# A two-layer attention and mixture-of-experts kernel: expert rows stored to rows of their own, and the score subtraction divided between engines

## The chip, the cores and the metric

One core of one Trainium2 chip. The metric is the device time of one execution in microseconds. Several runs give a median; one further execution was profiled, and its trace is what the rows below come from.

## The reference

8192 tokens (32 batches of 256) of 128 features pass through two layers. Layer 0 is an additive-score attention and a feed-forward part with 4-bit quantised operands. Layer 1, in which the change lies:

```
xn = layernorm(x)
q, k, v = xn @ Wqkv.T + b                       # 16 heads of 8
scores = q k^T / sqrt(8) * exp(-|decay| |i - j|)
attn_out = softmax(scores) v @ out_w.T + out_b
logits = xn @ wg.T + bg; the two largest of 8 experts, softmaxed over both
ffn_out = sum of w_e * ((silu(xn @ Wgate[e].T) * (xn @ Wup[e].T)) @ Wdown[e].T)
x = x + attn_out + ffn_out
```

The decay depends on the distance within a batch; all numbers are float32.

## The kernel before

`x` lies in SBUF throughout as 64 tiles of 128 tokens. Layer 0 runs up to about 530 us. A routing block (L932 to L1125) normalises `x` into `y`, computes logits, and on VectorE, one instruction after another, each token's two experts, weights `w1` and `w2`, and the row in each expert's region of the DRAM tensor `x_rows` to which it goes (`slot1`, `slot2`), a table of the row and the weight columns of each tile of 128 expert rows, and (L1118 to L1125) the rows `back1` and `back2` at which the results will lie.

The last block (from L1255) does attention for all 32 batches and the experts beside it. Every engine has a program of its own, written out by hand and tied to the others by semaphores. A batch is a pass through 16 slots, one per head. In slot `s` TensorE multiplies q and k (L1391); VectorE multiplies by the decay and takes row maxima, in two halves of 128x256 (L1619); the maxima are subtracted, again in two halves; TensorE transposes the result two slots later (`turn`, L1352); ScalarE takes the exponential (L1460). `SLOT_OPS` (L1141) puts further steps into most slots, which share one PSUM bank (`misc`) and so follow one another: the next batch's transposed input and its q, k and v (`nT`, `qk`, `v`), the product with v (`pv`, L1360), its transposition and normalisation (`oT`, L1375, L1576, L1578), and the projection (`aT`, L1377, and `pr`, L1379), whose sum VectorE takes at L1585.

q and k are split into three bfloat16 parts, ScalarE and VectorE in turns (`split_a`, `rest_a`, `split_b`, `rest_b`, slots 2 to 5). When the last part is there SyncE writes them to DRAM (L1265) and, once that has landed, reads them back in 12 transfers in the stacked form that L1391 takes (L1270): the *restacking*. TensorE begins batch n+1 only when it has landed.

Batches come in three kinds (`batches`, L1220). The first `FREE` = 5 have no expert work: ScalarE does both halves of the subtraction (L1467), and GpSimd stores the rows of `y` to `x_rows` by 128 indirect stores, one per token tile and expert choice, and 8 for padding rows (L1692, L1695). Then `MB` = 23 tile batches, with `TPB` = 6 expert tiles each, placed by `TILE_OPS` (L1144): `gu` (L1329, gate and up products), ScalarE's tanh, VectorE's `hidden` (L1547, L1549), `hT` (L1334, transposes), ScalarE's copy, and `yx` (L1339, the down product, and L1343, the transpose of a later tile's rows into the same bank). VectorE copies both out together (`yx_copy`, L1555); SyncE stores the results to `y_rows` (L1259), and GpSimd loads the next rows (L1249) and does both halves of the subtraction (L1672). In the `LAST` = 4 gather batches ScalarE subtracts again, GpSimd fetches each token's two result rows by indirect loads (L1716, 128 in all, seven buffers a side), VectorE adds them with their weights (`combine`, L1529 to L1537), and SyncE stores `out` in four parts and a fifth at the very end (L1292).

The block begins with four memsets of the stacked operands on GpSimd (L1688), ahead of its indirect stores; VectorE begins with `va` and the copy L1541 (`norm_next`).

## Time and profile before

| | |
|---|---|
| median of 3 runs | 1953.91 us (1953.1 to 1955.56) |
| profiled execution, its own time | 1954.75 us |
| its span, first to last instruction | 1952.9 us |
| TensorE, busy share of the span | 75% |
| VectorE | 69% |
| GpSimd | 50% |
| ScalarE | 45% |
| first score product of the first batch | 664.2 us |
| tile batches | 826.3 to 1773.5 us |

Lines of groups name the line, the engine and operation, the output and inputs, their shapes and the count; behind the first bar stand the busy time and the mean nanoseconds of one, behind the second the idle time of the engine just before them and what ended it. Timeline lines begin with start and duration in us, and end with the idle time before them in brackets. PE is TensorE, PEld its weight loads, DVE VectorE, ACT ScalarE, POOL GpSimd and SPq SyncE's queue. The span is 1.85 us shorter than the execution's own time.

### The profile page before, as it was taken

The numbers are of one execution on the slowest core, as the hardware profiler recorded it, in microseconds if no ns is written. First come the engines' busy times: TensorE is split into PE (matmuls) and PEld (weight loads), VectorE is DVE, ScalarE is ACT, GpSimd is POOL, SyncE is SP. The second block draws the span as 40 slices with busy tenths as digits, with TensorE's granted clock in tenths as the row PEclk, the third lists the DMA queues.
The fourth block names the chain that finished last, engine by engine and source line by source line (L and its number), as shares of the span: only waits on it lengthen the run. The fifth ranks groups of instructions, "written<-read, shape, count | busy, mean of one in ns | idle before, by whom it ended". The sixth has DMA issues, their size and how long they took to land.

```text
span 1952.9 us, 39264 instructions
## 1 busy us (share of the span) xinstructions
PE 1472.4 (75%) x9869; PEld 1049.2 (54%) x9870; DVE 1340.8 (69%) x4228; ACT 879.3 (45%) x1801; POOL 981.6 (50%) x1373
## 2 busy tenths in 40 slices
PE   2547466656672377599999999999999999997664
PEld 1436344444472245366666666666666666665443
DVE  7889799999847355366666666666666666665665
ACT  1431342424231378544444454444444444445664
POOL 1433366666600777644444444444444444446776
PEclk9778787878755699899999999999999999998877
DMA  3000000000030344322332223322223322234454
GB/s 107 0 0 0 1 0 0 0 0 0 1 139 0 79 89 94 76 42 50 53 53 45 44 40 55 53 47 46 40 52 52 51 46 42 48 52 68 102 111 97
DMA packets 105270, 91.44 MB, mean 47 GB/s; under 512 B 13392, under 2 KB 92048, under 8 KB 104832
## 3 DMA queue, kind: packets, MB, share of 16 engines
q1 hardware_dynamic: 92192, 64.15, 19.0%
q0 software_dynamic: 13024, 26.70, 5.2%
q8 instruction: 19, 0.31, 0.1%
q14 instruction: 35, 0.29, 0.1%
HBM read 55.60 MB, written 35.19 MB: 46 GB/s over the span
## 4 chain that ended last, share of the span: by engine, by line
PE 38%; POOL 9%; DVE 8%; issue 8%; DMA 3%; DVEq 1%; ACT 0%; POOLq 0%; ACTq 0%
PE bank L1329 13%; POOL moe_x_rows L1692 6%; PE bank L1352 5%; PE bank L1360 5%; PE bank L1339 5%; PE bank L1391 4%; PE bank L1334 3%; DVE sc L1619 3%; DMA wum<-moe_y_rows,back 2%; DVE hh L1547 2%; POOL wgm L1716 1%; DVE qk L1514 1%; POOL wum L1716 1%; PE bank L1319 1%; PE bank L1379 1%
## 5 line engine op out<-in xcount | busy, mean ns | idle before, releaser
L1619 DVE CUSTOM_DVE_ANT_0 sc<-bank,decay 128x256 f32<-128x256 f32 x1024 | 392.3, 421 | 381.9 <-PE bank L1391 365.6
L1672 POOL TENSOR_SCALAR sc<-sc,rmx 128x256 f32<-128x256 f32 x736 | 358.8, 498 | 452.0 <-DVE rmx L1619 449.1
L1460 ACT ACTIVATE pt<-bank 128x512 f32<-128x512 f32 x512 | 304.3, 594 | 246.0 <-PE bank L1352 231.6
L1352 PE MATMUL bank<-ident,sc 128*128 128x128 f32 x2048 | 321.7, 280 | 12.7 <-ACT sc L1467 12.5
L1352 PEld LDWEIGHTS bank<-ident,sc 128*128 128x128 f32 x2048 | 247.4, 144 | 32.4 <-ACT sc L1467 24.4
L1391 PE MATMUL bank<-kst,qst 96*128 96x256 bf16 x1024 | 203.2, 280 | 39.0 <-DMA kst<-qk_parts 34.7
L836 PE MATMUL bank<-wgu,f_xqT 128*128 128x352 f32 x256 | 116.3, 614 | 86.0 <-DVE f_hq L655 85.5
L1391 PEld LDWEIGHTS bank<-kst,qst 96*128 96x128 bf16 x1024 | 98.3, 100 | 148.3 <-issue 107.9
L1451 ACT ACTIVATE hh<-bank 128x512 f32<-128x512 f32 x138 | 82.7, 599 | 208.4 <-PE bank L1329 208.4
L1360 PE MATMUL bank<-pt,va 128*32 128x256 f32 x2048 | 143.6, 400 | 39.7 <-DVE qk L1514 26.4
L1329 PE MATMUL bank<-wgm,yx 128*128 x276 | 151.7, 631 | 15.3 <-DVE yx L1555 6.2
L1467 ACT ACTIVATE sc<-sc,rmx 128x256 f32<-128x256 f32 x288 | 130.1, 500 | 72.6 <-DVE rmx L1619 71.2
L1339 PE MATMUL bank<-wdm,hT 128*128 x1104 | 149.8, 279 | 0.0
L1692 POOL DMA_INDIRECT moe_x_rows<-y,slot x128 | 125.9, 983 | 41.7 <-issue 41.7
L1329 PE MATMUL bank<-wum,yx 128*128 x276 | 141.4, 594 | 0.0
L1339 PEld LDWEIGHTS bank<-wdm,hT 128*128 128x128 f32 x1104 | 133.9, 191 | 11.8 <-issue 9.5
L836 PEld LDWEIGHTS bank<-wgu,f_xqT 128*128 128x128 f32 x256 | 62.2, 255 | 123.7 <-issue 109.9
L1249 POOL DMA_DIRECT2D xr<-moe_x_rows x143 | 82.7, 578 | 62.3 <-issue 60.4
L783 ACT ACTIVATE f_sg<-bank 128x704 f32<-128x704 f32 x32 | 24.3, 758 | 194.4 <-PE bank L836 194.4
L1360 PEld LDWEIGHTS bank<-pt,va 128*32 128x32 f32 x2048 | 55.3, 112 | 88.3 <-ACT pt L1460 29.2
L1549 DVE SCALAR_TENSOR_TENSOR hh<-hh,bank 128x512 f32<-128x512 f32 x138 | 94.8, 687 | 4.8
L1547 DVE SCALAR_TENSOR_TENSOR hh<-hh,bank 128x512 f32<-128x512 f32 x138 | 94.2, 683 | 0.0
(257 smaller groups left out, 2759.5 us busy)
## 6 DMA issues: line engine op xcount, KB each, us to landing
qk_parts<-qkp SPq DMA_DIRECT2D x33, 384.0 KB
qst<-qk_parts SPq DMA_DIRECT2D x198, 64.0 KB
kst<-qk_parts SPq DMA_DIRECT2D x198, 64.0 KB
xr<-moe_x_rows POOLq DMA_DIRECT2D x143, 64.0 KB, 2.1
...
wum<-in_w_up_t_dram SPq DMA_DIRECT2D x1, 2048.0 KB, 14.9
```

The source lines that it names most:

```text
L836: mm = pe.matmul(bank[2 * g + k][:, 0:FI], xqT[j][:, k * P:(k + 1) * P], wgu[:, g * FI:(g + 1) * FI], start=True, stop=True)
L1329: mm = pe.matmul(b[:, :], yx[(i - 2) % TPB][:, D:2 * D], w[:, bass.ds(col, HID)], start=True, stop=True)
L1339: mm = pe.matmul(G_BANK[:, 0:D], hT[:, c * P:(c + 1) * P], wdm[:, bass.ds(col + c * D, D)], start=(c == 0), stop=(c == HC - 1))
L1352: mm = pe.transpose(T_BANK[u % 2][:, c * S + i * P:c * S + (i + 1) * P], sc[u % 4][:, i * S + c * P:i * S + (c + 1) * P], ident[:, :])
L1360: mm = pe.matmul(misc[i * VW:(i + 1) * VW, 0:S], va[j][:, (c * H1 + g * HG + i) * VW:(c * H1 + g * HG + i + 1) * VW], pt[(g % 2) * HG + i] ...
L1391: mm = pe.matmul(S_BANK[s % 2][:, i * S:(i + 1) * S], qst[j][:, s * S + i * P:s * S + (i + 1) * P], kst[j][:, s * S:(s + 1) * S], start=Tr ...
L1460: act.activation(pt[u % (2 * HG)][:, :], T_BANK[u % 2][:, :], ACT.Exp, scale=-1.0).then_inc(exped, 1)
L1467: ins = act.activation(sc[s % 4][:, i * S:(i + 1) * S], sc[s % 4][:, i * S:(i + 1) * S], ACT.Identity, scale=-1.0, bias=rmx[:, q:q + 1])
L1547: dve.scalar_tensor_tensor(hh[:, :], hh[:, :], 1.0, g_bank(i, j)[:, :], ALU.add, ALU.mult).then_inc(h_half, 1)
L1619: ins = dve.tensor_tensor_reduce(sc[s % 4][:, i * S:(i + 1) * S], S_BANK[s % 2][:, i * S:(i + 1) * S], decay[:, i * S:(i + 1) * S], 1.0, - ...
L1672: ins = pool.tensor_scalar(sc[s % 4][:, i * S:(i + 1) * S], sc[s % 4][:, i * S:(i + 1) * S], -1.0, rmx[:, q:q + 1], ALU.mult, ALU.add)
L1692: pool.indirect_dma_start(x_rows[:, :], bass.IndirectOffsetOnAxis(ap=s[:, t:t + 1], axis=0), y[:, t * D:(t + 1) * D], None).then_inc(scatt ...
```

## The change

Rows of `x_rows` become 130 floats: 128 features, the row of a new DRAM tensor `slot_rows` that this token's result for this choice belongs to, and the token's weight for it. The columns are filled in `y` for the first choice, and switched by GpSimd for the second when all 64 stores of the first have landed. In a tile batch ScalarE copies the transposed rows (`xT`) and the results times the weight (`yw`) out of PSUM, two instructions for the one of VectorE. GpSimd stores `yw` by an indirect store whose offsets are the column in `xr`; SyncE loads the next rows into six buffers, when that store has landed. At the end SyncE loads `slot_rows` in 16 transfers of 512 KB, into the space of the gate and up weights and of `y`, and VectorE adds them to `x` in 16 additions of 1024 columns, fourteen in slots of the last two batches. The gathers, `back1`, `back2` and `y_rows` are gone. `LAST` is 2, so `FREE` is 7.

Of the subtraction's halves, the first starts after the first maximum, on ScalarE in the first seven batches and on GpSimd in all others; the second is VectorE's in every batch, right behind the maxima. The operand memsets move to VectorE and ScalarE.

```diff
-        y = sb("y", [P, (NT + 4) * D])
+        RW = D + 2
+        y = sb("y", [P, (NT + 4) * RW])
...
-        LAST = (NB - MB) // 4 * 2
+        LAST = 2
...
-        x_rows = nc.dram_tensor("moe_x_rows", [DUMMY + P, D], F32).ap()
-        y_rows = nc.dram_tensor("moe_y_rows", [TPB * MB * P, D], F32).ap()
+        SPARE = TT - 2 * NT
+        x_rows = nc.dram_tensor("moe_x_rows", [DUMMY + SPARE * P, RW], F32).ap()
+        y_tiles = y[:, :].rearrange("p (t w) -> p t w", w=RW)
+        SUMS = P * NT
+        slot_rows = nc.dram_tensor("moe_slot_rows", [2 * SUMS + (SPARE + NE) * P, D], F32).ap()
...
-                then(dve.tensor_tensor(w2[:, :], w2[:, :], w1[:, :], ALU.mult))
+                then(dve.tensor_tensor(w2[:, :], w2[:, :], w1[:, :], ALU.mult),
+                     dve.tensor_copy(y_tiles[:, 0:NT, D + 1], w1[:, :]))
...
-
-                then(dve.tensor_tensor(cnt[:, :], src[:, :], tl[:, :], ALU.subtract))
-                then(dve.tensor_scalar(cnt[:, :], cnt[:, :], float(P), None, ALU.mult))
-                then(dve.tensor_tensor(cnt[:, :], cnt[:, :], ebase[:, :], ALU.subtract))
-                then(dve.tensor_tensor(by_e(rows[:, :]), by_e(rows[:, :]), over_t(cnt[:, :]), ALU.add))
-                for oh, slot in ((oh1, back1), (oh2, back2)):
-                    then(dve.tensor_tensor(oh[:, :], oh[:, :], rows[:, :], ALU.mult))
-                    then(dve.tensor_reduce(slotf[:, :], by_e(oh[:, :]), X, ALU.add))
-                    then(dve.tensor_copy(slot[:, :], slotf[:, :]))
...
+        assert 4 * CW == NE * HID
+        rows1 = [(wgm if c < 4 else wum)[:, c % 4 * CW:(c % 4 + 1) * CW] for c in range(8)]
+        rows2 = [y[:, c * CW:(c + 1) * CW] for c in range(8)]
+        rows1_in, rows2_in = [sem(f"m_rows1_in{c}") for c in range(8)], [sem(f"m_rows2_in{c}") for c in range(8)]
+        rows1_added, rows2_added, out_done = sem("m_rows1_added"), sem("m_rows2_added"), sem("out_done")
+        ADD_AT = {}
+        for c, at_slot in enumerate((7, 9, 11, 13, 15, 17, 19)):
+            ADD_AT[at_slot] = (1, c)
+        for c, at_slot in enumerate((21, 23, 25, 27, 29, 30, 31)):
+            ADD_AT[at_slot] = (2, c)
...
-            if unroll:
-                for n in range(NB - LAST, NB):
-                    body(n, n % 2, GATHER)
-            else:
-                with eng.Fori(0, LAST // 2) as it:
-                    for j in range(2):
-                        body(it * 2 + NB - LAST + j, j, GATHER)
+            for n in range(NB - LAST, NB):
+                body(n, n % 2, LAST_ONES)
...
-                            sp.wait_ge(yx_copied, t + 3)
+                            sp.wait_ge(y_out[i], (n - FREE) * 16 + 16)
                             sp.sem_inc(sp_passed, 1)
-                            store_rows(i, t)
...
+                            load_rows(sp, i, t + NX)
+
+                def first_loads():
+                    sp.wait_ge(scattered, (2 * NT + NE) * 16)
+                    for i in range(NX):
+                        load_rows(sp, i, i)
+
+                def load_slot_rows():
+                    for i in range(TPB):
+                        sp.wait_ge(y_out[i], MB * 16)
+                    sp.wait_ge(n_copied, NB)
+                    for k, rows, landed in ((0, rows1, rows1_in), (1, rows2, rows2_in)):
+                        by_p = slot_rows[k * SUMS:(k + 1) * SUMS, :].rearrange("(p t) d -> p (t d)", p=P)
+                        for c in range(8):
+                            sp.dma_start(rows[c], by_p[:, c * CW:(c + 1) * CW]).then_inc(landed[c], 16)
+
+                def store_out(c):
+                    sp.wait_ge(rows2_added, c + 1)
+                    sp.dma_start(out[c * CT * P:(c + 1) * CT * P, :].rearrange("(t p) d -> p t d", p=P),
+                                 x[:, c * CT * D:(c + 1) * CT * D].rearrange("p (t d) -> p t d", d=D)).then_inc(out_done, 16)
...
                 sp.wait_ge(stack_zeroed, 4)
                 stack(0, 0)
-                batches(sp, body, lambda: None, lambda: None, unroll=True)
-                store_out(NT - 2 * LAST, NT)
-                sp.wait_ge(out_done, (LAST + 1) * 16)
-                for i in range(TPB):
-                    sp.wait_ge(y_out[i], MB * 16 + 16)
+                batches(sp, body, first_loads, load_slot_rows)
+                for c in range(8):
+                    store_out(c)
...
-                        pe.wait_ge(yx_copied, t + 1)
+                        pe.wait_ge(xT_copied, t + 1)
+                        pe.wait_ge(y_weighted, t + 1)
                         for b, w in ((G_BANK, wgm), (U_BANK, wum)):
-                            mm = pe.matmul(b[:, :], yx[(i - 2) % TPB][:, D:2 * D], w[:, bass.ds(col, HID)], start=True, stop=True)
+                            mm = pe.matmul(b[:, :], xT[i % NY][:, :], w[:, bass.ds(col, HID)], start=True, stop=True)
                         mm.then_inc(gu_full, 1)
...
-                    pe.wait_ge(subbed, n * UNITS + s - LAG + 1 + EARLY)
                     pe.wait_ge(exped, n * UNITS + s - LAG - 1 + EARLY)
                     for i in range(QT):
+                        pe.wait_ge(subbed[i], n * UNITS + s - LAG + 1 + EARLY)
...
                 def subtract(n, s):
 
-                    act.wait_ge(scored_max, n * UNITS + s + 1 + EARLY)
-                    for i in range(QT):
-                        q = (s % 4) * QT + i
-                        ins = act.activation(sc[s % 4][:, i * S:(i + 1) * S], sc[s % 4][:, i * S:(i + 1) * S],
-                                             ACT.Identity, scale=-1.0, bias=rmx[:, q:q + 1])
-                    ins.then_inc(subbed, 1)
+                    act.wait_ge(max_first, n * UNITS + s + 1)
+                    q = (s % 4) * QT
+                    act.activation(sc[s % 4][:, 0:S], sc[s % 4][:, 0:S], ACT.Identity, scale=-1.0,
+                                   bias=rmx[:, q:q + 1]).then_inc(subbed[0], 1)
+
+                def rows_out(n, i):
+
+                    t = tile(n, i)
+                    act.wait_ge(yx_full, t + 3)
+                    act.activation(xT[(i + 2) % NY][:, :], g_bank(i, 0)[:, D:2 * D], ACT.Copy).then_inc(xT_copied, 1)
+                    k = n if i >= NY else n - 1
+                    if not (isinstance(k, int) and k < FREE):
+                        act.wait_ge(y_out[(i - NY) % TPB], (k - FREE) * 16 + 16)
+                    act.activation(yw[i % NY][:, :], g_bank(i, 0)[:, 0:D], ACT.Copy,
+                                   scale=xr[i][:, D + 1:D + 2]).then_inc(y_weighted, 1)
...
+                        if kind == FIRST:
                             subtract(n, s)
...
+                for st in kst:
+                    act.activation(st[:, :].bitcast(F32), zero_tile[0:KZ, 0:1].broadcast_to((KZ, H1 * S // 2)),
+                                   ACT.Copy).then_inc(stack_zeroed, 1)
...
-                def combine(t, place, count):
-
-                    dve.wait_ge(gathered[place], count)
+                def add_slot_rows(k, c):
+                    v = x[:, c * CW:(c + 1) * CW]
+                    if k == 1:
+                        dve.wait_ge(rows1_in[c], 16)
+                        dve.tensor_tensor(v, v, rows1[c], ALU.add).then_inc(rows1_added, 1)
...
+                        dve.wait_ge(rows2_in[c], 16)
+                        dve.wait_ge(rows1_added, c + 1)
+                        dve.tensor_tensor(v, v, rows2[c], ALU.add).then_inc(rows2_added, 1)
+
+                def subtract(n, s):
+                    dve.wait_ge(scored_max, n * UNITS + s + 1 + EARLY)
                     dve.sem_inc(dve_passed, 1)
-                    v = x[:, bass.ds(t * D, D)]
-                    dve.scalar_tensor_tensor(v, g1[place], w1[:, bass.ds(t, 1)], v, ALU.mult, ALU.add).then_inc(added1, 1)
-                    dve.wait_ge(added1, t + 1)
-                    dve.sem_inc(dve_passed, 1)
-                    dve.scalar_tensor_tensor(v, g2[place], w2[:, bass.ds(t, 1)], v, ALU.mult, ALU.add).then_inc(added2, 1)
+                    q = (s % 4) * QT + 1
+                    dve.tensor_scalar(sc[s % 4][:, S:2 * S], sc[s % 4][:, S:2 * S], -1.0, rmx[:, q:q + 1], ALU.mult,
+                                      ALU.add).then_inc(subbed[1], 1)
 
...
-                def yx_copy(n, i, j):
-
-                    dve.wait_ge(yx_full, tile(n, i) + 3)
-                    dve.wait_ge(y_out[i], (n - FREE) * 16 + 16)
-                    dve.tensor_copy(yx[i][:, :], g_bank(i, j)[:, 0:2 * D]).then_inc(yx_copied, 1)
...
-                        ins.then_inc(scored_max, 1)
+                            ins.then_inc((max_first, scored_max)[i], 1)
+                        subtract(n, s)
                         if tiles:
                             for op, i in TILE_OPS.get(s - 1, []):
                                 if op == "gu":
                                     hidden(n, i, j)
-                        if kind == GATHER and s >= UNITS - GPB:
-                            k = s - (UNITS - GPB)
-                            combine((n - NB + LAST) * GPB + k, k % GB, (n - NB + LAST) * 64 + (k // GB + 1) * 32)
+                        if kind == LAST_ONES and (n - NB + LAST) * UNITS + s in ADD_AT:
+                            add_slot_rows(*ADD_AT[(n - NB + LAST) * UNITS + s])
...
                 norm_next(0)
+                for st in qst:
+                    dve.memset(st[:, :].bitcast(U32), 0).then_inc(stack_zeroed, 1)
...
-                for t in range(NT - 2 * LAST, NT):
-                    combine(t, t % GB, (t // GB + 1) * 32)
+                add_slot_rows(1, 7)
+                add_slot_rows(2, 7)
...
+                def body(n, kind):
+                    for s in range(UNITS):
+                        pool.wait_ge(max_first, n * UNITS + s + 1)
+                        pool.sem_inc(pool_passed, 1)
+                        q = (s % 4) * QT
+                        pool.tensor_scalar(sc[s % 4][:, 0:S], sc[s % 4][:, 0:S], -1.0, rmx[:, q:q + 1], ALU.mult,
+                                           ALU.add).then_inc(subbed[0], 1)
+                        if kind == MOE:
+                            for op, i in TILE_OPS.get((s - 2) % UNITS, []):
+                                if op == "yx" and (s >= 2 or not (isinstance(n, int) and n == FREE)):
+                                    rows_home(n if s >= 2 else n - 1, i)
...
+                def rows_home(n, i):
+
+                    pool.wait_ge(y_weighted, tile(n, i) + 3)
                     pool.sem_inc(pool_passed, 1)
-                    load_rows(pool, (i + 2) % NX, tile(n, i) + 2 + NX)
-
-                for st in (*qst, *kst):
-                    pool.memset(st[:, :].bitcast(U32), 0).then_inc(stack_zeroed, 1)
-
+                    pool.indirect_dma_start(slot_rows[:, :], bass.IndirectOffsetOnAxis(ap=xr[i][:, D:D + 1].bitcast(U32), axis=0),
+                                            yw[i % NY][:, :], None).then_inc(y_out[i], 16)
+
...
+                pool.iota(row_id2[:, :], [[1, NT]], base=SUMS, channel_multiplier=NT).then_inc(id2_made, 1)
+                pool.iota(pad_id[:, :], [[P, NE]], base=2 * SUMS, channel_multiplier=1).then_inc(id2_made, 1)
+                for v in pad_rows:
+                    pool.memset(v, 0.0).then_inc(id2_made, 1)
                 for t in range(NT):
-                    for s in (slot1, slot2):
-                        pool.indirect_dma_start(x_rows[:, :], bass.IndirectOffsetOnAxis(ap=s[:, t:t + 1], axis=0),
-                                                y[:, t * D:(t + 1) * D], None).then_inc(scattered, 16)
+                    scatter(t, slot1)
+                pool.wait_ge(scattered, NT * 16)
+                pool.wait_ge(id2_made, NE + 2)
+                for e in range(NE):
+                    pool.tensor_copy(pad_rows[e][:, D:D + 1].bitcast(I32), pad_id[:, e:e + 1]).then_inc(switched, 1)
+                pool.tensor_copy(y_tiles[:, 0:NT, D].bitcast(I32), row_id2[:, :]).then_inc(switched, 1)
+                pool.tensor_copy(y_tiles[:, 0:NT, D + 1], w2[:, :]).then_inc(switched, 1)
+                pool.wait_ge(switched, NE + 2)
+                for t in range(NT):
+                    scatter(t, slot2)
                 for e in range(NE):
                     pool.indirect_dma_start(x_rows[:, :], bass.IndirectOffsetOnAxis(ap=padrow_i[:, e:e + 1], axis=0),
-                                            zero_tile, None).then_inc(scattered, 16)
...
-                for t in range(NT):
-                    if t >= GB:
-                        pool.wait_ge(added2, t - GB + 1)
-                    for g, s in ((g1, back1), (g2, back2)):
-                        pool.indirect_dma_start(g[t % GB], None, y_rows[:, :],
-                                                bass.IndirectOffsetOnAxis(ap=s[:, t:t + 1], axis=0)).then_inc(gathered[t % GB], 16)
+                        body(it * 2 + FREE + 1 + j, MOE)
+                rows_home(NB - LAST - 1, TPB - 1)
+                for n in range(NB - LAST, NB):
+                    body(n, LAST_ONES)
 
```

## Rows read from the trace of the kernel before

**Rows 1.** The stage of tile batches: us, busy us (count) by engine, PEclk, DMA share, GB/s

```profile
826.20:1773.50 947.30, 895.58 (x6580) 634.33 (x6579) 610.07 (x2254) 462.21 (x828) 438.00 (x873) 1.00 0.29 48
```

**Rows 2.** Timeline, TensorE, first score product of batches 0, 3, 4, 5, 28, 31

```profile
664.23 0.40 PE L1391 MATMUL bank<-kst,qst 96*128 96x256 bf16 x1 [20.32 <-DMA kst<-qk_parts]
...
754.86 0.28 PE L1391 MATMUL bank<-kst,qst 96*128 96x256 bf16 x1 [3.19 <-DMA kst<-qk_parts]
...
785.46 0.28 PE L1391 MATMUL bank<-kst,qst 96*128 96x256 bf16 x1 [3.06 <-DMA kst<-qk_parts]
...
826.25 0.42 PE L1391 MATMUL bank<-kst,qst 96*128 96x256 bf16 x1
...
1773.46 0.27 PE L1391 MATMUL bank<-kst,qst 96*128 96x256 bf16 x1
...
1896.02 0.42 PE L1391 MATMUL bank<-kst,qst 96*128 96x256 bf16 x1
```

**Rows 3.** Timeline, SyncE's queue, the q/k transfer ahead of two restackings

```profile
768.07 0.35 SPq L1265 DMA_DIRECT2D qk_parts<-qkp  x1
...
1377.93 0.33 SPq L1265 DMA_DIRECT2D qk_parts<-qkp  x1
```

**Rows 4.** Timeline, weight loads, the first transpose of expert rows

```profile
824.81 0.18 PEld L1413 LDWEIGHTS bank<-ident,xr 128*128 128x128 f32 x1 [11.92 <-DMA xr<-moe_x_rows]
```

**Rows 5.** Timeline of all engines, slots 1 and 2 of a tile batch

```profile
1366.59 0.68 DVE L1547 SCALAR_TENSOR_TENSOR hh<-hh,bank 128x512 f32<-128x512 f32 x1
...
1366.88 0.94 POOL L1672 TENSOR_SCALAR sc<-sc,rmx 128x256 f32<-128x256 f32 x2 [1.55 <-DVE rmx L1619]
...
1368.74 1.07 PE L1360 MATMUL bank<-pt,va 128*32 128x256 f32 x16 [1.10 <-DVE qk L1514]
```

**Rows 6.** Timeline, TensorE, later in the same batch

```profile
1376.20 0.44 PE L1377 MATMUL bank<-ident,at 128*128 128x128 f32 x2 [0.43 <-DVE at L1578]
...
1395.84 1.12 PE L1329 MATMUL bank<-wgm,yx 128*128 x2 [0.29 <-DVE yx L1555]
...
1399.21 0.27 PE L1343 MATMUL bank<-ident,xr 128*128 128x128 f32 x1
```

**Rows 7.** Timeline, VectorE, from L1119 to the last L1125

```profile
629.96 0.17 DVE L1119 TENSOR_SCALAR cnt<-cnt 128x8 f32<-128x8 f32 x1
...
634.22 0.20 DVE L1125 CAST back<-slotf 128x64 uint32<-128x64 f32 x1
```

**Rows 8.** The copy L1541: durations ns min/median/max; its first instance in the timeline

```profile
L1541 DVE COPY nin<-y x34: 285/290/1743, 636.9 to 1917.0; 128x256 f32 x30, 128x256 f32<-128x256 f32 x4
...
636.86 1.74 DVE L1541 COPY nin<-y 128x256 f32<-128x256 f32 x1
```

**Rows 9.** Groups by form: busy us, mean ns, idle before

```profile
L1467 ACT ACTIVATE sc<-sc,rmx 128x256 f32<-128x256 f32 x288 | 130.1, 500 | 72.6 <-DVE rmx L1619 71.2
...
L1046 DVE TENSOR_SCALAR dist<-dist,dd 128x512 f32<-128x512 f32 x1 | 0.5, 486 | 0.0
...
L440 DVE TENSOR_SCALAR dg<-ident,mx 128x128 f32<-128x128 f32 x2 | 0.5, 284 | 0.0
...
L1105 DVE TENSOR_TENSOR past<-ctA,tno 128x1152 f32<-128x1152 f32 x1 | 1.4, 1357 | 0.0
```

**Rows 10.** Timeline, VectorE, the end of the last batch

```profile
1932.35 0.35 DVE L1537 SCALAR_TENSOR_TENSOR x<-wum,w,x 128x128 f32 x1 [0.22 <-DVE x L1534]
...
1933.33 0.08 DVE L1619 DVE_READ_ACCUMULATOR2_ANT rmx<- 128x1 f32 x1
...
1943.01 0.35 DVE L1534 SCALAR_TENSOR_TENSOR x<-wgm,w,x 128x128 f32<-128x128 f32 x1 [0.19 <-DVE x L1585]
...
1948.84 0.35 DVE L1537 SCALAR_TENSOR_TENSOR x<-wum,w,x 128x128 f32<-128x128 f32 x1
```

**Rows 11.** Landing of the row stores L1259 on SyncE's queue

```profile
DMA to landing us min/median/max: 1.5/4.1/10.8
```

**Rows 12.** Landing of the three weight loads L942

```profile
DMA to landing us min/median/max: 9.3/14.9/18.0
```

164 lines of the change are left out of this document (73 added, 91 removed).

## The prediction, written before the change was run

> **What bounds the kernel now.** I read the busy times of the long middle stage first, 23 batches with six expert tiles each [rows 1]: TensorE is busy 895.6 of 947.3 us, at the full clock. So a gain has to come from the five batches ahead of it and the four behind, and whatever makes TensorE wait in the middle counts 23 times.
>
> The first score product of a batch dates it [rows 2] (32 such rows). Batches 0 to 3 take 121.2/4 = 30.3 us each, the tile batches 947.2/23 = 41.2, the four gather batches with the tail 179.4.
>
> Next, what ends the waits. Batch 4 begins when its q/k operands have landed, 17.4 us after SyncE issued the transfer that starts their restacking; TensorE had waited 3.06 us [rows 2, 3]. A short batch is thus (time to that issue, here 13.2 us) + 17.4, whatever the engines do after. Behind batch 4 TensorE waits 11.92 us for expert rows [rows 4], since GpSimd's 136 indirect stores must have landed before.
>
> In a tile batch every wait of TensorE hangs on one short chain [rows 5] (the batch from 1362.2): maxima on VectorE up to 1366.67, `hidden` at once (1366.59), then the q/k copy L1514, and TensorE, which sat 1.10 us for it, goes on at 1368.74. Twice more: 0.43 us for L1578, and 0.29 us for the copy L1555 [rows 6]. VectorE is idle over a third of this stage [rows 1], but not in these chains.
>
> **The change, part by part**, against the profiled execution (span 1952.9, time 1954.75; the median of the runs is 1953.9, so 0.8 lower).
>
> *Routing.* The steps from L1119 to the last L1125 go [rows 7]: 4.5 us, with L1118 4.7, all serial on VectorE. One added copy stands beside another. The first normalised copy (L1541, 0.29 us) took 1.74 beside GpSimd's memset [rows 8]; the four memsets move to VectorE and ScalarE, where they fit before the q/k copy. TensorE's start is gated by ScalarE's own two fills, so I take 0.4 of the 1.45. Together **-5.1**.
>
> *Short batches.* Seven of them in place of five. The wait of 11.9 us goes: the stores had landed by 824 [rows 4], begin 5 us earlier now, have 12 small operations and one landing more (some 8 us), and batch 7 begins near 877. What is late next there is the restacking, as in every short batch. ScalarE now subtracts one half (0.45 to 0.50 us less a slot [rows 9]) and VectorE the other.
>
> The price of VectorE's half, called d: a `tensor_scalar` with a per-partition operand took 486 ns for 512 columns and 284 for 128 [rows 9]; between them, 256 columns cost 0.35. In front of it stands a wait on VectorE's own result with a semaphore increment. Its nearest row is L1534 to L1537: 0.22 us idle in a loop [rows 10]. Without the step the next operation starts with the accumulator read. So d = 0.22 + 0.35 = 0.57; the ends are 0.35 (no idle time) and 0.79 (blocked, rival D).
>
> Up to the issue of the transfer three such steps enter (slots 3 to 5) and two of ScalarE's halves leave: 3 x 0.57 - 2 x 0.45 = +0.8; ends -0.2 and +1.7. A short batch takes 31.1. From the first score product to the first tile batch: 7 x 31.1 + 0.6 for the two transposes = 218.3 instead of 162.0: **+56.3**. Where VectorE's step delays GpSimd's stores, that is covered by 45 us of slack.
>
> *Tile batches.* TensorE's matmuls are the same. Six copies L1555 leave VectorE and become two ScalarE operations each; ScalarE is half idle [rows 1], so the product behind the 0.29 us wait no longer waits, and another such place gives 0.08. GpSimd loses half of its subtraction and gets six indirect stores; it is 46% busy, and needed only two slots later. The loads of expert rows go to SyncE's queue, behind the restacking: a store there landed after up to 10.8 us, others after 1.5 [rows 11], so I let a load wait for the restacking's end. The transfer ahead of it is issued 15.7 us into the batch [rows 3] (the same batch), its end is 17.4 later, and with 1.2 us of shift a row has landed by 34.5 to 36; the first one is wanted by L1343 at 37.0 [rows 6], 38 with the shifts. It fits by 2 us.
>
> But d enters VectorE's chain in each slot. Following rows 5: maxima, **d**, `hidden`, q/k copy, so TensorE waits 1.10 + 0.57. At L1377 again +0.57. At the transposes before the 0.29 us wait +0.57 - 0.29 = +0.3. Two places that had slack of 0.4 give +0.15 and +0.2 (the ninth slot's transposes after the residual add; the next batch's first transposes). With the 0.08 back: +1.7 at d = 0.57, +1.3 at 0.50. I take 1.5, x 23 = **+34.5**; ends 0 and 2.9 a batch.
>
> *The end.* After the last tile batch come two batches. Its last indirect store lands near 4 us into batch 30 (1 us of issue, 2 to 3 of landing); then SyncE issues 16 loads of 512 KB, 8.4 MB, on the queue that the restacking for batch 31 also uses. Three loads of 2 MB landed 9.3 to 18.0 us after issue [rows 12]: 6.3 MB in 18.9 us from the first issue (0.95 before the third), 1.5 of it latency as in the shortest landings of rows 11. 8.4 MB then need 21 to 25 us and end 28 to 31 us into the batch. The q/k transfer, issued near 13, stands behind them, and the restacking takes about 15 more: batch 31 begins 46 us after batch 30, not 31. This new wait is the largest thing that the change adds in one place.
>
> Batch 31: VectorE's maxima and halves 16 x (0.77 + 0.57) = 21.4, the other steps 5.7, eight of the additions of 1024 columns at 1.22 (from 1.36 for 1152 [rows 9]) 9.8, and 1 of starting: 37.9 to the last maximum (37.4 before). From there to the end it was 19.5, with eight pairs of weighted additions in it (1943.0 to 1949.2) [rows 10]; these 6.2 leave and two additions (2.6) come: 15.9. Together 46 + 37.9 + 15.9 = 99.8 instead of 179.4: **-79.6**. The 30 us of waiting cover five additions and most of the loads; without them the additions would cost 6 more.
>
> Sum: -5.1 + 56.3 + 34.5 - 79.6 = +6.1 on 1954.75 is 1960.9, and 1960 against the median: slower by 0.3%. About 0.2% is what a measurement of this kernel can tell from no change.
>
> **A rule weighed.** A copy that took 0.29 us at the median took 1.74 while GpSimd filled a tile [rows 8]. So the two engines can hold each other up. GpSimd starts 0.21 us after the maxima and takes 0.47 a half [rows 5]: its half ends 0.43 + 0.21 + 0.47 = 1.11 into the slot, VectorE's at 0.77 + 0.57 = 1.34. If only the last end counts, this costs nothing, and so my sum has it.
> The Trainium skill ("SBUF — State Buffer", Who interferes with whom) says that a `tensor_scalar` in its two-port mode and a GpSimd operation exclude each other for a whole instruction, the later one waiting. By that rule the halves, which overlap in each slot, would run one after the other, and the time is that of rival D.
>
> **Rivals.**
> A. *VectorE's half is hidden.* Its idle third swallows it, TensorE catches up between the chains, a tile batch costs 41.2 to 41.9. For it: VectorE idles over 1 us before most maxima. Against it: those gaps end with TensorE's score product, so they don't move ahead. Time 1926 to 1944. This is the case on the other side: below 1.06 us more a batch the kernel is faster by 0.2%.
> B. *The bulk loads don't hold the restacking* (the queues share the engines packet by packet, or the loads are quicker): batch 31 begins at 31 to 35, time 1945 or less. Against it: stores behind the restacking landed only when it was over [rows 11].
> C. *Rows or stores come late in tile batches.* The store of tile 0 is issued about 20 us into the batch, inside the restacking; a transfer in such company took up to 10.8 us [rows 11], so it lands by 31, and ScalarE wants its buffer at 33. If it is 1 us late each time, so is the next product: +23, 1983.
> D. *The two halves exclude each other*, VectorE's doing all its work after GpSimd's end and 0.1 of release: it ends at 1.56 in place of 1.34, d = 0.79, and with three to four places a batch +0.7 x 23 = +16: 1975.
> E. *The scatter still ends late.* It would have to be 45 us later; I give it nothing. That the change does nothing is excluded by the batch counts.
>
> **Chances.** The forecast's own case (1948 to 1970) 0.40, of it 0.29 slower and 0.11 the same; A 0.22 and B 0.12 faster; C 0.12 and D 0.08 slower; 0.06 for offsetting errors, the same. Faster 0.34, same 0.17, slower 0.49. The range 1936 to 1978 holds the forecast's case, B and D, over half of A and a little of C: 8 in 10.
>
> **What would show it.** First score products of batch 0 near 659, batch 7 near 877, batch 30 near 1859, batch 31 46 us later with TensorE waiting for the q/k operands over 10 us. In a tile batch of 42.5 to 43 us: 1.6 to 1.7 us before L1360's products, 0.9 to 1.0 before those of L1377, VectorE's new step 0.35 us with 0.2 idle before it, no wait for expert rows. The prediction is wrong if the tile batches stay at 41.2 (A) or pass 44 (C, D), or if batch 31 follows after 31 to 35 us (B).

## The result, and the profile after

| | time, us | ratio to before (95%) |
|---|---|---|
| before | 1954.47 median of 4 runs (1953.1 to 1955.56) | |
| after | 2062.18 median of 4 runs (2058.99 to 2068.2) | 1.0555 (1.0529 to 1.0581) |
| forecast | 1960, range 1936 to 1978 | |

The change makes the kernel 5.5% slower. The direction is the forecast's, the size is not: 108 us in place of 6. The profiled execution of after has a span of 2059.1 us and a time of 2060.87.

First the timeline, TensorE's first score product of batches 0, 7, 30 and 31 (start, duration, idle time before it), answering to [rows 2]:

```profile
659.32 0.61 PE L1416 MATMUL bank<-kst,qst 96*128 96x256 bf16 x2 [19.17 <-DMA kst<-qk_parts]
...
878.88 0.64 PE L1416 MATMUL bank<-kst,qst 96*128 96x256 bf16 x2
...
1963.62 0.38 PE L1416 MATMUL bank<-kst,qst 96*128 96x256 bf16 x2
...
2011.77 0.61 PE L1416 MATMUL bank<-kst,qst 96*128 96x256 bf16 x2 [20.04 <-DMA kst<-qk_parts]
```

Batch 0 begins at 659.3 (forecast 659), batch 7 at 878.9 (877). Then come 23 tile batches in 1084.7 us, 47.2 each, where the forecast had 42.7. Batch 31 follows batch 30 after 48.1 us (46), and the end comes 95.5 us after the start of batch 30 (99.8). Against the terms of the sum, the tile batches took 137.5 us more than before where it had 34.5: 103.0 us of the miss lie there. Elsewhere are only 0.2 (the start), 1.2 (the short batches) and -4.3 (the end), 100.1 in all. With 1960.9 that gives the 2060.9 measured to within 0.1.

Next the stage of tile batches by windows (the columns of [rows 1]), the whole stage and then three stretches around the start of batch 18:

```profile
879.20:1963.80 1084.60, 935.40 (x6580) 646.67 (x6579) 687.88 (x2482) 535.99 (x1103) 312.99 (x504) 0.97 0.27 42
1394.70:1398.40 3.70, 0.05 (x1) 0.00 (x0) 0.43 (x2) 0.60 (x1) 0.43 (x1) 1.00 0.09 25
1398.40:1405.20 6.80, 6.33 (x14) 3.48 (x15) 2.20 (x11) 1.53 (x3) 0.95 (x2) 0.50 0.04 10
1405.20:1493.00 87.80, 75.75 (x559) 53.12 (x557) 57.19 (x205) 45.12 (x94) 26.45 (x42) 1.00 0.28 45
```

TensorE has the same 6580 products as in [rows 1] but 39.8 us more busy time, and its granted clock is 0.97. The second row is a hole of 3.7 us in which nearly nothing runs. In the third TensorE works at a granted clock of 0.50 (1.2 GHz) for 6.8 us, so it does there the work of 3.4 us. In the fourth it is back at 2.4 GHz. The timeline of all engines shows the hole's end:

```profile
1394.15 0.60 PE L1377 MATMUL bank<-ident,sc 128*128 128x128 f32 x4
...
1394.79 0.60 ACT L1485 ACTIVATE pt<-bank 128x512 f32<-128x512 f32 x1
1397.87 0.21 DVE L1616 RECIPROCAL rz<-bank 128x8 f32<-128x8 f32 x1 [3.93 <-issue]
1398.12 0.23 DVE L1618 TENSOR_TENSOR at<-bank,rz 128x64 f32<-128x64 f32 x1
...
1398.47 0.69 PE L1336 MATMUL bank<-ident,nin 128*128 128x128 f32 x2 [3.72 <-DVE at L1618]
```

VectorE starts its next instruction 3.93 us late, and the view names "issue": it waited for nothing that the profile shows. Everybody else waits for VectorE. The hole stands at every second tile batch, where VectorE's loop of two batches jumps back. TensorE's waits from 1200 to 1600 (us in total, times, longest):

```profile
PE bank L1336 <- DVE at L1618: 18.1, 5, 3.7
PE bank L1354 <- issue: 17.0, 41, 0.7
PE bank L1385 <- DVE qk L1559: 10.9, 8, 1.6
PE bank L1402 <- DVE at L1618: 8.0, 8, 1.1
PE bank L1359 <- DVE hh L1600: 4.4, 8, 0.6
```

The first line is the hole. The second (L1354, the gate products; before, it was L1329) is 2.0 us a batch, where before it was 0.5. The third and fourth (L1360 and L1377 in [rows 5, 6]) are what the forecast had: 1.6 (0.6 to 1.2 in the batch behind a hole), and 0.93 to 1.09. The fifth is new. From the page, the queue that fetches instructions, and VectorE's new step:

```profile
q14 instruction: 87, 0.71, 0.2%
...
L1585 DVE TENSOR_SCALAR sc<-sc,rmx 128x256 f32<-128x256 f32 x512 | 182.7, 357 | 77.6 <-DVE rmx L1654 29.3
```

Before, that queue had 35 packets (all of 8 KB) in the whole run and none between 946 and 1780 us. Now it has 87, five in each pass of two tile batches.

### The profile page after: what moved, and what is told of

Same layout as the page of the kernel before. It is cut to its first block, busy times and chain, and to the rows that moved or that the text cites. A ratio compares the mean times of both kernels' runs of the same rounds, so it can differ in the third digit from the quotient of the medians.

```text
span 2059.1 us, 39140 instructions
## 1 busy us (share of the span) xinstructions
PE 1505.8 (73%) x9869; PEld 1063.1 (52%) x9870; DVE 1439.7 (70%) x4480; ACT 894.1 (43%) x1905; POOL 741.9 (36%) x924
## 4 chain that ended last, share of the span: by engine, by line
PE 37%; DVE 13%; issue 11%; DMA 5%; SPq 2%; DVEq 1%; ACT 0%; POOL 0%; POOLq 0%; ACTq 0%
PE bank L1354 14%; PE bank L1377 5%; DVE sc L1654 4%; PE bank L1385 4%; PE bank L1416 4%; PE bank L1359 3%; PE bank L1364 3%; DMA kst<-qk_parts 3%; DVE hh L1598 3%; DMA qk_parts<-qkp 2%; SPq L1285 1%; DVE hh L1600 1%; DVE qk L1559 1%; DVE sc L1585 1%; PE bank L1339 1%
## 5 line engine op out<-in xcount | busy, mean ns | idle before, releaser
L1707 POOL TENSOR_SCALAR sc<-sc,rmx 128x256 f32<-128x256 f32 x400 | 190.4, 476 | 854.6 <-DVE rmx L1654 852.9
L1377 PE MATMUL bank<-ident,sc 128*128 128x128 f32 x2048 | 323.1, 281 | 2.3 <-POOL sc L1707 1.7
L1377 PEld LDWEIGHTS bank<-ident,sc 128*128 128x128 f32 x2048 | 249.9, 145 | 17.2 <-issue 4.3
L1585 DVE TENSOR_SCALAR sc<-sc,rmx 128x256 f32<-128x256 f32 x512 | 182.7, 357 | 77.6 <-DVE rmx L1654 29.3
L1354 PE MATMUL bank<-wgm,xT 128*128 x276 | 164.2, 678 | 46.1 <-issue 46.1
L1385 PE MATMUL bank<-pt,va 128*32 128x256 f32 x2048 | 138.6, 388 | 35.3 <-DVE qk L1559 31.5
L1718 POOL DMA_INDIRECT moe_slot_rows<-yw,xr x138 | 139.9, 1014 | 46.7 <-issue 43.8
L1354 PE MATMUL bank<-wum,xT 128*128 x276 | 149.9, 626 | 0.0
L1600 DVE SCALAR_TENSOR_TENSOR hh<-hh,bank 128x512 f32<-128x512 f32 x138 | 94.8, 687 | 4.8
L1359 PE MATMUL bank<-ident,hh 128*128 128x128 f32 x552 | 88.0, 282 | 12.7 <-DVE hh L1600 12.7
L1480 ACT ACTIVATE hT<-bank 128x512 f32<-128x512 f32 x138 | 82.4, 597 | 33.9 <-PE bank L1359 32.7
```

The costliest lines, as they stand in the source:

```text
L1354: mm = pe.matmul(b[:, :], xT[i % NY][:, :], w[:, bass.ds(col, HID)], start=True, stop=True)
L1359: mm = pe.transpose(G_BANK[:, c * P:(c + 1) * P], hh[:, c * P:(c + 1) * P], ident[:, :])
L1377: mm = pe.transpose(T_BANK[u % 2][:, c * S + i * P:c * S + (i + 1) * P], sc[u % 4][:, i * S + c * P:i * S + (c + 1) * P], ident[:, :])
L1385: mm = pe.matmul(misc[i * VW:(i + 1) * VW, 0:S], va[j][:, (c * H1 + g * HG + i) * VW:(c * H1 + g * HG + i + 1) * VW], pt[(g % 2) * HG + i] ...
L1585: dve.tensor_scalar(sc[s % 4][:, S:2 * S], sc[s % 4][:, S:2 * S], -1.0, rmx[:, q:q + 1], ALU.mult, ALU.add).then_inc(subbed[1], 1)
L1707: pool.tensor_scalar(sc[s % 4][:, 0:S], sc[s % 4][:, 0:S], -1.0, rmx[:, q:q + 1], ALU.mult, ALU.add).then_inc(subbed[0], 1)
```

## The experiments

Two things looked new: VectorE's loop seemed to be fetched again in each pass, and TensorE waited in more places than three. VectorE's instruction stream can be counted. The first instruction of its loop of tile batches is number 1136 before and 1251 after, its length 327 and 369. In each pass two packets come at the jump and three more when VectorE has done some 7, 133 and 245 instructions of it. With stretches of 128 instructions (an assumption here, weighed in part 7) that begin some 48 off the count, the loop before lies over three, the loop after over four, by 4 instructions.

**1. Moving the loops, not touching them.** Instructions that only count up a semaphore that nobody reads, ahead of the first batch and between the short and the tile batches.

```diff
+                for _ in range(96):
+                    dve.sem_inc(dve_passed, 1)
                 dve.sem_inc(scored_max, EARLY)
...
-                batches(dve, body, lambda: None, lambda: None)
+                batches(dve, body, lambda: [dve.sem_inc(dve_passed, 1) for _ in range(20)], lambda: None)
```

> The kernel after the change with 96 instructions that only count up a semaphore put ahead of VectorE's batches and 20 more ahead of its loop of tile batches; the loops themselves are untouched. In the trace of the changed kernel every second tile batch ends in a hole of 3.7 us in which VectorE has nothing to wait for but its own instructions, 5 packets of 8 KB on the instruction queue fall into each pass of the loop (none in the kernel before), and TensorE then runs at half clock for 6.2 us. Counted by VectorE's instructions the packets stand 128 apart, and the loop of 369 instructions lies over four such stretches, by 4 instructions; the added ones move it so that it lies within three. Theory (where the code lies): the instruction packets leave the loop, each pass loses 3.7 us and the half clock behind it (about 3.1), over 11 passes 70 to 75 us, some 8 us more in the short batches whose loop is also moved within three stretches, against up to 5 us for the added instructions: 1980 to 1995 us. Rival (the hole is a wait for data, such as the store of a tile's rows or the restacked q and k): holes and packets stay, 2062 to 2068 us.

Measured 2007.39 us (2003.43 to 2007.63), ratio to before 1.0263 (1.0245 to 1.028): 55 less. The tile batches are all 44.4 to 44.9 us long. The gain is less than the expected 70 to 75 and the time outside the expected range: the tile batches went from 1084.7 to 1027.6 us, 57 less (10 jumps back, not 11, at 5.7 us each), the short batches only from 219.6 to 217.3, and the first maximum moved from 660.1 to 667.3.

The control has 32 in place of the 20:

> As the run before in the list, with 32 added instructions ahead of the loop of tile batches in place of 20, so that this loop again lies over four stretches of 128 while the loop of the short batches stays within three. Theory (where the code lies): the holes of 3.7 us at every second tile batch are back, with 5 instruction packets a pass, the short batches stay without: 70 to 75 us above that run, 2052 to 2065 us. Rival (the added instructions helped by their number or by shifting VectorE against the others): as that run, within 5 us.

Measured 2068.82 us (2068.3 to 2075.44), 1.0593 (1.0571 to 1.0615). Twelve idle instructions, put into VectorE's program alone, cost 61.4 us, 57.4 of them in the tile batches. So the packets of this queue that come and go with them are VectorE's. VectorE's longest wait for nothing, from 900 to 1750:

```profile
DVE rz L1616 <- issue: 30.1, 8, 3.9
```

The instruction queue in its page:

```profile
q14 instruction: 78, 0.64, 0.1%
```

and in the page of e1_code_fits, where the loop holds:

```profile
q14 instruction: 28, 0.23, 0.0%
```

The other way round, in the kernel before:

```diff
                 def first_tiles():
+                    for _ in range(60):
+                        dve.sem_inc(dve_passed, 1)
```

> The kernel before the change with 60 instructions that only count up a semaphore ahead of VectorE's loop of tile batches and nothing else. That loop has 327 instructions and lies within three stretches of 128; moved by 60 it lies over four. Theory (where the code lies): the same holes appear in the kernel before: 11 passes at 6 to 7 us each, 2015 to 2030 us, with instruction packets in every pass. Rival (a loop that short is never fetched again, what counts is that the changed one is longer; or the hole is of the change's own waits): 1954 to 1960 us.

Measured 1983.81 us (1979.35 to 1983.96), 1.0141 (1.0124 to 1.0158), 29 us slower. The theory holds, its size not. The packets are there (35 in the whole run before), and VectorE's hole is shorter (from 900 to 1750):

```profile
q14 instruction: 85, 0.70, 0.1%
...
DVE rz L1578 <- issue: 24.9, 10, 2.6
```

**2. VectorE's half back to GpSimd in the tile batches**, code within three stretches (90 idle instructions ahead of the batches in place of 96 and 20).

```diff
-                        subtract(n, s)
+                        if not tiles:
+                            subtract(n, s)
...
+                            pool.wait_ge(scored_max, n * UNITS + s + 1 + EARLY)
+                            pool.sem_inc(pool_passed, 1)
+                            pool.tensor_scalar(sc[s % 4][:, S:2 * S], sc[s % 4][:, S:2 * S], -1.0, rmx[:, q + 1:q + 2], ALU.mult,
+                                               ALU.add).then_inc(subbed[1], 1)
```

> The kernel after the change, both VectorE loops within three stretches of 128 (90 added instructions ahead of the batches), and GpSimd takes both halves of the subtraction in the tile batches, so that VectorE's chain there has no subtraction. Theory (VectorE's longer chain is behind the longer waits for qk, at and hh: 64 us in all in the changed kernel where the kernel before has 34): those waits fall back to about 1.0 and 0.4 us and none, some 25 to 30 us less than the first run of this list: 1955 to 1968 us. Rival (what is left of the miss is ScalarE's two copies of the rows, 46 us of waits ahead of the first product with the gate weights): within 8 us of that run.

Measured 1944.5 us (1942.64 to 1947.12), 0.995 (0.9933 to 0.9966): 62.9 less than e1_code_fits, twice what I expected, and below the kernel before. A tile batch takes 41.8 us, 2.9 less. The waits for qk and at are 1.1 and 0.4 again, the one for the hidden rows is gone, and the gate products wait 11.5 us from 1200 to 1600 where e1_code_fits has 18.5.

**3. The half alone, in the kernel before.** GpSimd keeps the first half, which here starts behind both maxima; no counting instruction ahead of VectorE's; 88 idle instructions ahead of the loop (not shown).

```diff
                         ins.then_inc(scored_max, 1)
                         if tiles:
+                            dve.wait_ge(scored_max, n * UNITS + s + 1 + EARLY)
+                            dve.tensor_scalar(sc[s % 4][:, S:2 * S], sc[s % 4][:, S:2 * S], -1.0, rmx[:, q:q + 1], ALU.mult,
+                                              ALU.add).then_inc(subbed[1], 1)
```

> The kernel before the change with one part of the change alone: VectorE takes the second half of the subtraction in the tile batches, GpSimd the first. VectorE's loop of tile batches, now 365 instructions, is moved within three stretches of 128 by 88 added ones ahead of it. The prediction on record priced this part at 1.5 us a tile batch (35 us over 23), by three places of 0.5 us. Theory (it costs more, since every wait of TensorE for VectorE or for what follows from it grows by the half's 0.5 us, the gate products' too): 2.2 to 3 us a tile batch, 50 to 70 us: 2005 to 2025 us. Rival (the sum on record): 1985 to 1995 us.

Measured 2011.34 us (2009.81 to 2011.61), 1.0294 (1.0278 to 1.031): 57.5 us more with this part, 54 of them in the tile batches. One takes 43.5 us, 2.3 more. TensorE's waits from 1200 to 1600:

```profile
PE bank L1361 <- DVE qk L1516: 13.3, 9, 1.5
PE bank L1330 <- issue: 9.3, 18, 0.6
PE bank L1378 <- DVE at L1583: 7.3, 9, 0.8
PE bank L1335 <- DVE hh L1551: 4.5, 10, 0.5
PE bank L1330 <- DVE yx L1557: 2.9, 10, 0.3
```

Where the kernel before waits 1.1 for qk and 0.43 for at [rows 5, 6], this one waits 1.5 and 0.8. Each of the nine batches has 0.5 for the hidden rows, which was not there, and 1.3 in all ahead of the gate products ((9.3 + 2.9)/9.2), where it was 0.5.

**4. Its place in the slot.** The half behind the two `hidden` operations, otherwise e1_code_fits:

```diff
-                        subtract(n, s)
+                        if not tiles:
+                            subtract(n, s)
                         if tiles:
...
                                     hidden(n, i, j)
+                            subtract(n, s)
```

> The run e1_code_fits (2007.4 us) with VectorE's half of the subtraction moved behind the two hidden operations of its slot in the tile batches; the half stays on VectorE. There a tile batch waits 1.6 us for qk, 0.93 for at, 0.55 once for the hidden rows and 1.9 in all ahead of the gate products, against 1.1, 0.43, none and 1.1 with GpSimd subtracting both halves. Theory (what the half costs is VectorE's 0.5 us ahead of whatever TensorE waits for next, place by place): the wait for the hidden rows goes, those for qk and at stay, and a tile batch becomes 0.5 to 1.2 us shorter: 1980 to 1996 us. Rival (the cost is that VectorE has too much to do as a whole in a slot): the waits move to the next slot and the time stays within 5 us of 2007.

Measured 1977.25 us (1974.67 to 1981.47), 1.0112 (1.0095 to 1.0128): 30 less. A tile batch takes 43.3 us. The wait for the hidden rows is gone, those for at fell to 0.7, those for qk stayed 1.5 to 1.6. So 1.4 of the 2.9 us were its place, if not more: where it stands behind `hidden`, VectorE's half lies beside GpSimd's indirect store (1.01 us) in 35 of 148 slots from 1200 to 1600, and takes 518 to 543 ns there in place of 353.

And e1_code_fits without the counting instruction between wait and subtraction (and with 50 idle instructions ahead of the loop of tile batches in place of 96 and 20):

```diff
                     dve.wait_ge(scored_max, n * UNITS + s + 1 + EARLY)
-                    dve.sem_inc(dve_passed, 1)
```

> The kernel after the change without the instruction that VectorE issues between its wait for its own maximum and its half of the subtraction (it only counts up a semaphore), so that the subtraction waits itself; and 50 such instructions ahead of the loop of tile batches. The loops are 301 and 337 instructions long and lie within three stretches of 128. With the counting instruction VectorE idles 0.15 us ahead of the 0.35 us half (e1_code_fits), without it 0.035 (g3_before_with_half), where the half cost 2.3 us a tile batch against 2.9 between e3_pool_takes_both and e1_code_fits. Theory (VectorE's half costs its length, idle time and all, at every place where TensorE waits for VectorE): each place falls from 0.50 to 0.39 us, a tile batch from 44.7 to 44.1 us, 12 to 15 us in all: 1992 to 1997 us against 2007.4 of e1_code_fits. Rival (g3's lower cost is from the rest of the kernel before, as its copies on VectorE): 2003 to 2008 us. With the code over four stretches it would be 2050 or more.

Measured 1992.13 us (1989.75 to 1994.61), 1.019 (1.0173 to 1.0207). The time is the theory's, its reason is not: a tile batch fell only from 44.7 to 44.4 us, 5.7 us over 23, and the other 9 come from the missing 96 instructions (first maximum at 658.0 in place of 667.3). The waits stand where they stood. The two halves in the timeline, first in e1_code_fits, then here, show why:

```profile
1219.10 0.47 POOL L1709 TENSOR_SCALAR sc<-sc,rmx 128x256 f32<-128x256 f32 x1 [1.05 <-DVE rmx L1654]
1219.37 0.35 DVE L1585 TENSOR_SCALAR sc<-sc,rmx 128x256 f32<-128x256 f32 x1 [0.15 <-DVE rmx L1654]
...
1218.19 0.48 POOL L1708 TENSOR_SCALAR sc<-sc,rmx 128x256 f32<-128x256 f32 x1 [3.13 <-DVE rmx L1653]
1218.37 0.45 DVE L1584 TENSOR_SCALAR sc<-sc,rmx 128x256 f32<-128x256 f32 x1
```

Without the counting instruction VectorE's half begins 0.11 us sooner (0.036 us idle in place of 0.15), nearer to GpSimd's, and takes 455 ns in place of 353 on average of all 144 from 1200 to 1600. It ends 0.15 us behind GpSimd's, as it ended 0.16 behind it before. What the idle time gave, the length took back: d is 0.49 in place of 0.50, not the 0.39 that was expected. The 0.25 us that a tile batch did gain is more than that explains, and stays open.

**5. ScalarE's two copies.** One activation over both parts in place of a copy and a weighted copy; GpSimd weights from it ahead of its store. On top of e3_pool_takes_both:

```diff
-                    act.activation(xT[(i + 2) % NY][:, :], g_bank(i, 0)[:, D:2 * D], ACT.Copy).then_inc(xT_copied, 1)
...
-                    act.activation(yw[i % NY][:, :], g_bank(i, 0)[:, 0:D], ACT.Copy,
-                                   scale=xr[i][:, D + 1:D + 2]).then_inc(y_weighted, 1)
+                    act.activation(xy[i % NY][:, :], g_bank(i, 0)[:, 0:2 * D], ACT.Copy).then_inc(xT_copied, 1)
...
+                    pool.tensor_scalar(yw[i % NY][:, :], xy[i % NY][:, 0:D], xr[i][:, D + 1:D + 2], None, ALU.mult)
```

> The run e3_pool_takes_both (1944.5 us; GpSimd subtracts both halves in the tile batches, VectorE's loops within three stretches of code) with one more part taken back: ScalarE copies rows and turned rows out of the bank in one activation, as VectorE did before, and GpSimd weights the rows from that copy ahead of its store. In e3_pool_takes_both TensorE still waits 1.1 us a tile batch ahead of the first product with the gate weights (0.45, 0.19, 0.28 to 0.39 and 0.42 in front of four of the six tiles), where the kernel before has 0.5. Theory (the wait is ScalarE's two copies of 278 and 362 ns one behind the other, against one of about 385): the waits fall to some 0.3 to 0.6 us a batch, 23 batches give 10 to 18 us: 1927 to 1935 us. Rival (the wait is for ScalarE's place in the order, behind the exponentials, not for its second copy): within 4 us of 1944.5; GpSimd's added 0.4 us a tile could then cost up to 5.

Measured 1929.6 us (1928.82 to 1931.71), 0.9876 (0.9859 to 0.9892): 14.9 less, 11.4 of them in the tile batches. A tile batch takes 41.3 us, as in the kernel before, and from 1200 to 1600 its waits are

```profile
PE bank L1384 <- DVE qk L1554: 10.9, 10, 1.1
PE bank L1353 <- issue: 5.5, 19, 0.3
PE bank L1401 <- DVE at L1613: 4.3, 10, 0.4
```

The same edit on e1_code_fits, to see whether the parts add up:

> e1_code_fits (2007.4 us, VectorE subtracts one half, both loops within three stretches of code) with ScalarE's one copy of rows and turned rows and GpSimd's weighting, as in f1_one_copy. It crosses the two parts: e1 to e3_pool_takes_both took 62.9 us, e3 to f1 14.9 us. Theory (the two parts cost at places of their own and add up): 15 us less than e1_code_fits: 1989 to 1996 us, with the waits for qk, at and the hidden rows as they were and those ahead of the gate products down by 0.6 to 0.9 us a tile batch. Rival (they share the gate products' waits, of which VectorE's half sets the larger part): less than 6 us from the copy, 2001 to 2008 us.

Measured 2001.79 us (1997.77 to 2005.38), 1.0238 (1.0222 to 1.0253): only 5.6 less, the rival's number. The tile batches say less: they fell by 8.6 us (1027.6 to 1019.0, 0.4 a batch) where they had fallen by 11.4 on e3_pool_takes_both, and batch 31 came 5 us later behind batch 30, which nothing here explains. So the two parts share some 3 us in the gate products' waits (12.4 us from 1200 to 1600, against 18.5 and 5.5) and otherwise add up.

**6. The end.** The sixteen bulk loads behind the storing and restacking for batch 31 (the last argument is what `batches` calls as `after_30`), on top of e3_pool_takes_both:

```diff
+            body(NB - 2, 0, LAST_ONES)
+            after_30()
+            body(NB - 1, 1, LAST_ONES)
...
-                batches(sp, body, first_loads, load_slot_rows)
+                batches(sp, body, first_loads, lambda: None, load_slot_rows)
```

> The run e3_pool_takes_both with the sixteen bulk loads of the stored rows (8.4 MB) issued behind the storing and restacking of q and k for batch 31 on SyncE's queue instead of ahead of it. In e3_pool_takes_both batch 31's first scores wait 18.7 us for the restacked k. Theory (that wait is for the bulk loads ahead in the queue): it goes or falls below 3 us; the additions of the stored rows then come later, some 12 us later at the start, and may hold VectorE a few us: 10 to 18 us faster, 1927 to 1935 us. Rival (the transfers share the DMA engines whatever their order, or the additions now hold VectorE as long): within 5 us of 1944.5.

Measured 1946.68 us (1943.44 to 1950.87), 0.9963 (0.995 to 0.9977): nothing, 2.2 above e3_pool_takes_both. VectorE's longest wait in the last two batches:

```profile
DVE x L1576 <- DMA wgm<-moe_slot_rows: 17.4, 1, 17.4
```

The 18.7 us for k went and the same time appeared at the first addition of stored rows, on VectorE, where TensorE's next operands are made. The same on f1_one_copy:

> f1_one_copy and f3_bulk_behind_restack together. If both parts hold they lie at different stretches of the run and add up: 1912 to 1922 us. If only one holds: 1927 to 1935 us.

Measured 1935.16 us (1933.87 to 1937.46), 0.9902 (0.9886 to 0.9919), 5.6 above f1_one_copy. Only 2.8 of them lie behind the start of batch 30; the short batches took 219.7 us in place of 215.2, though nothing was changed there. With the additions where the rows are there:

```diff
-        for c, at_slot in enumerate((7, 9, 11, 13, 15, 17, 19)):
+        for c, at_slot in enumerate(range(16, 23)):
...
-        for c, at_slot in enumerate((21, 23, 25, 27, 29, 30, 31)):
+        for c, at_slot in enumerate(range(23, 30)):
```

> f4_one_copy_bulk_behind (1935.2 us) with the additions of the stored rows moved to where the rows are there: one in each of slots 16 to 29 of the last two batches (all in batch 31) in place of every second slot from 7 on. In f4_one_copy_bulk_behind VectorE waited 17.3 us for the first loaded rows, which land 33 us after batch 30 begins, about where batch 31 would begin. Theory (the wait only moved from TensorE's restacked k to VectorE's first addition): with the additions later it goes, batch 30 takes 33 to 35 us in place of 48.8 in f1_one_copy, and batch 31 has 14 additions of 1.22 us beside its own work, 7 of them more than before, up to 9 us: 1918 to 1926 us against 1929.6 of f1_one_copy. Rival (VectorE is full in batch 31, two batches' additions in one take back all of it): 1928 to 1935 us.

Measured 1922.73 us (1919.61 to 1924.31), 0.9841 (0.9827 to 0.9854). Batch 31 now follows after 34.3 us.

**7. Without added instructions.** g1_adds_later with the counting instruction out in place of the 90 added ones:

> g1_adds_later (1922.7 us) without any added instruction: the counting one ahead of VectorE's half (now only in the short and the last batches) is taken out instead, which leaves VectorE's loops 301 and 299 instructions long and, by the count, both within three stretches of 128 where they stand. In g1_adds_later the 90 added instructions stand ahead of the first batch, which there begins 6 to 9 us later than in the kernels without them (666.8 against 658.0 in h1_half_without_count). Theory (the added instructions cost that): 1913 to 1918 us. Rival (the start is covered by something else, a later batch takes it back): 1920 to 1924 us. If the loop of tile batches were over four stretches after all: 1945 us or more.

Measured 1911.93 us (1909.06 to 1914.97), 0.9784 (0.977 to 0.9797), the fastest kernel here. 40 idle instructions between its two loops:

> i1_fits_unpadded with 40 added instructions between VectorE's two loops. The loop of tile batches, the shortest of all here with 299 instructions, then lies over four stretches of 128. Theory (where the loop lies decides, its length only through that): 4 to 6 instruction packets of 8 KB in each pass and a hole in VectorE at each, between the 2.6 us a pass of e2_before_shifted and the 5.6 us of e1c_code_control: 28 to 62 us above i1_fits_unpadded. Rival (a loop of that length is never fetched again, the earlier holes came with loops over 320 long): within 5 us of it.

Measured 1937.31 us (1935.03 to 1942.62), 0.9905 (0.989 to 0.992): 25.4 more, just below the expected range. VectorE's waits from 975 to 1780:

```profile
DVE rz L1611 <- issue: 24.9, 10, 2.7
```

So a loop of 299 instructions is fetched again at one place and not at another. Over all kernels here there are 10 positions of loops of 263 to 369 instructions without fetching in each pass and 5 with it. Three stretches of 128 tell all 15 apart (begun 46 to 56 instructions off the count). Of all lengths of stretch from 20 to 420, whatever the number of them held, only 126 to 133 do so; two of 256 do for no offset.

## Why the prediction was wrong, by its own steps

**Routing, short batches, end: right in the main.** -5.1 us gave batch 0 at 659 (659.3). Short batches 31.1 us each and 218.3 in all: 219.6 measured. Their own loop was fetched again too; what that cost is not resolved, as the kernels with the loop within three stretches took 215.2 to 221.6. At the end the step "batch 31 begins 46 us after batch 30" gave 48.1, with 20.0 us of waiting for k. The rest, 53.8, was too long: 34.4 to the last maximum (37.9) and 13.0 behind it (15.9). Of the 3.5, 1.1 is d (16 x 0.07, below); the rest was not looked into. Rival B is out, and so is C: TensorE has no wait for expert rows in the tile batches. One slip hung on nothing: with its own terms the ends of the +0.8 are 0.05 and 1.5, not -0.2 and +1.7.

**Tile batches, the failed step: "I take 1.5, x 23", measured 6.0.** The runs split it into three parts:
- *The code, 2.5 us a batch* (57.4 us over 23, e1c_code_control against e1_code_fits, which differ by twelve idle instructions). The prediction has no such term. It counted what the instructions cost where they run, and not that 42 more of them in a loop, and 115 more ahead of it, move it over a fourth stretch. Of the 5.7 us at a jump, 3.5 to 3.7 are TensorE's idle time. The half clock behind it makes up the other 2: it costs up to 3.4, and part of that comes back as shorter waits later in the batch (0.6 to 1.2 for qk in place of 1.6).
- *VectorE's half, 2.9 us* (e1_code_fits against e3_pool_takes_both: 44.7 and 41.8; alone in the kernel before, 2.3, where d was 0.39: 0.036 idle, and 0.36 with GpSimd's half beginning behind VectorE's). The price of one step was right: 0.35 us and 0.15 idle, d = 0.50 where 0.57 was taken. The places were not. The prediction had three, and small rests at two more; rival A had none, and VectorE's idle third swallowed nothing. Measured: 0.5 at qk, 0.5 at at, 0.5 at the hidden rows (L1359), where the list had nothing, and 0.9 ahead of the gate products, spread over the batch; 0.5 more is in no wait. Half of it is the order within the slot, ahead of `hidden` (f2_subtract_behind_hidden: 1.4 us less).
- *ScalarE's two copies, 0.5 us* (e3_pool_takes_both to f1_one_copy, 960.8 to 949.4 us of tile batches; 0.4 where VectorE's half is there). The prediction gave 0.3 back at this place instead ("no longer waits"): it looked at ScalarE's load, and not at 0.28 and 0.36 us one behind the other between TensorE's transpose and its next gate product.

Together 2.5 + 2.9 + 0.5 = 5.9, and f1_one_copy, without all three, is at 41.3 where the kernel before is at 41.2.

Of the signs that the prediction named to tell itself right, all came but the length of a tile batch (47.2 in place of 42.5 to 43) and with it the start of batch 30: 1.6 us ahead of L1385's products, 0.9 to 1.1 ahead of those of L1402, the new step 0.35 us long with 0.15 idle, rows in time, batch 31 late by 20 us of waiting. They only showed the places that it had counted. The length spoke, but it was to mean rival C or D above 44, and it was neither.

**The rule weighed.** In the changed kernel VectorE's half takes 353 ns beside GpSimd's of 476 (1200 to 1600), as the 0.35 taken from [rows 9] for an operation alone. So rival D's price was not paid: d is 0.50 and not 0.79. But that the two exclude each other is not out. GpSimd's half ends 0.19 us after VectorE's has begun, and VectorE's ends 0.16 behind it. Where GpSimd's ended 0.31 after (h1_half_without_count), VectorE's took 0.10 longer and still ended 0.15 behind it. The Trainium skill ("SBUF — State Buffer", Who interferes with whom) has the two exclude each other where the operation is in its two-port mode; the trace of h1_half_without_count agrees, if some 0.15 us of VectorE's 0.35 is all that must lie behind GpSimd's end. In the changed kernel GpSimd's half ended just early enough for this to cost nothing, which is luck: the prediction had its end at 1.11 and VectorE's at 1.34 and asked only which came last.

**The rule that bears on the missing term.** At each jump back VectorE stood up to 3.9 us with nothing to wait for but its own instructions. The Trainium skill ("Runtime: NRT & Kernel Launch", Instruction fetch mechanics) says that fetching ahead is sequential, and that a taken branch whose target is outside the window held forces a fetch before anything executes. By that rule a loop whose start is no longer held stalls once a pass, and the trace agrees with its 3.9 us. The same section of the Trainium skill has blocks of 16 KiB (256 instructions), two of them held. The measurement decides here: packets of 8 KB, and stretches of 126 to 133 instructions of which three are held.
